# Time-warping costs in four skewed column blocks on 16 partitions

**Profiler page.** One profiled execution on the slowest core, in us unless ns is written; L12 is line 12 of the kernel. 1 busy time (PEld: TensorE's weight loads), 2 busy tenths in 40 slices (PEclk: granted clock), 3 DMA queues, 4 the chain that ended last, 5 costly groups with the idle time before them and its releaser, 6 DMA issues. The chain is left out here.

```text
span 1843.2 us, 28292 instructions
## 1 busy us (share of the span) xinstructions
PE 1327.6 (72%) x9558; PEld 794.7 (43%) x9558; DVE 1107.6 (60%) x2156; ACT 922.3 (50%) x1528; POOL 362.2 (20%) x527
## 2 busy tenths in 40 slices
PE   2699999999910004588865999994588885619997
PEld 2365666666600003444534666663322223513443
DVE  2598989999658378867743111118888873332334
ACT  1487878888510004666641444434577773313333
POOL 3276767767500002100000000003100000000000
PEclk9799999999965556899985999997799996658998
DMA  4222212112000400000000000000000000020000
GB/s 140 57 72 59 68 53 68 67 55 71 18 9 0 17 1 6 1 2 2 2 3 24 12 23 11 23 0 2 1 1 1 1 1 12 2 65 2 0 0 23
DMA packets 39664, 44.93 MB, mean 24 GB/s; under 512 B 8712, under 2 KB 35184, under 8 KB 39120
## 3 DMA queue, kind: packets, MB, share of 16 engines
q1 hardware_dynamic: 37824, 43.09, 8.9%
q10 hardware_dynamic: 1728, 0.36, 0.1%
HBM read 40.68 MB, written 1.70 MB: 23 GB/s over the span
## 5 line engine op out<-in xcount | busy, mean ns | idle before, releaser
L1510 ACT ACTIVATE softmax_probs<-bank 128x512 f32<-128x512 f32 (+1 forms) x448 | 231.8, 570 | 128.2 <-PE bank L1417 68.5
L1474 DVE TENSOR_REDUCE softmax_neg_max<-bank 128x2 f32<-128x1024 f32 (+1 forms) x192 | 218.6, 1175 | 59.6 <-PE bank L1373 34.2
L1797 DVE SCALAR_TENSOR_TENSOR X<-bank,experts_gates,X 128x128 f32<-128x128 f32 x128 | 36.1, 344 | 200.2 <-PE bank L1749 200.2
L1778 ACT ACTIVATE moe_hidden<-bank,moe_b_expert 128x512 f32<-128x512 f32 x128 | 87.9, 687 | 135.0 <-PE bank L1741 135.0
L822 DVE SCALAR_TENSOR_TENSOR units_convolved<-bank,ssm_taps,units_convolved 128x509 f32<-128x509 f32 x192 | 143.1, 745 | 13.9 <-ACT units_convolved L732 8.9
L1244 POOL MEMSET attn_v<- 128x8192 f32 x2 | 13.8, 6924 | 669.1 <-POOLq L28 483.7
L1405 PE MATMUL bank<-attn_q_split,attn_k_split 64*128 64x512 bf16 (+3 forms) x512 | 102.6, 348 | 49.5 <-ACT softmax_probs L1510 25.9
L1741 PE MATMUL bank<-XT,moe_w 128*128 128x512 f32 x256 | 124.2, 621 | 1.7 <-DVE X L1790 1.7
L1431 PE MATMUL bank<-softmax_probs,attn_v 128*32 128x512 f32 (+3 forms) x1024 | 118.8, 536 | 6.6 <-ACT softmax_probs L1510 6.5
L1749 PEld LDWEIGHTS bank<-moe_w,moe_hidden 128*128 128x128 f32 x1024 | 118.1, 192 | 11.5 <-issue 11.5
L912 POOL TENSOR_TENSOR units_c_decayed<-units_c_decayed,units_b_c_t 128x768 f32<-128x768 f32 x64 | 116.6, 1822 | 20.8 <-ACT units_b_c_t L745 20.8
(11 more groups left out here) (362 smaller groups left out, 2915.5 us busy)
## 6 DMA issues: line engine op xcount, KB each, us to landing
units_c_decayed<-scratch_cum_decay SPq DMA_DIRECT2D x64, 384.0 KB, 3.6
moe_w<-in_ffn_w_dram SPq DMA_DIRECT2D x16, 256.0 KB, 3.0
ssm_w_conv<-in_ssm_winT_dram SPq DMA_DIRECT2D x1, 1152.0 KB, 9.2
ssm_x_t<-in_ssm_xT_dram SPq DMA_DIRECT2D x4, 256.0 KB, 5.2
ssm_w_gate<-in_ssm_winT_dram SPq DMA_DIRECT2D x1, 1024.0 KB, 11.4
moe_w<-in_ffn_w_dram SPq DMA_DIRECT2D x1, 1024.0 KB, 4.8
out_dram<-X SPq DMA_DIRECT2D x4, 256.0 KB, 2.4
ssm_seg_stationary<-scratch_cum_parts SPq DMA_DIRECT2D x48, 8.0 KB
```

Source lines behind the costliest of these rows:

```text
L1474: ve.tensor_reduce(dst[:, :, two[0]], src, AX, ALU.max, negate=True).then_inc(s1_read, 1)
L1510: ac.activation(pt[:, kt % 2, i, two[0]:two[-1] + 1, q0:], ps[S2[n % RING_S]][:, 0:len(two) * w].rearrange("p (j q) -> p j q", q=w), ACT.E ...
L1778: ac.activation(hid[:, b % 2, f, :], ps[n % 2][:], ACT.Gelu, bias=b1e[:, par, f:f + 1]).then_inc(h_out, 1)
```

**Timings so far.**

- median of three runs: 1841.18 us (1840.08 to 1849.19)
- the profiled execution's own time: 1845.0 us
- span of the profile: 1843.2 us
- VectorE busy, whole span: 1107.6 us (60%)
- TensorE busy, whole span: 1327.6 us (72%)
- ScalarE busy, whole span: 922.3 us (50%)

**Computes.**

```python
def _dtw_cost(D):                       # D: 32 x 512 distances of one batch
    row0 = jnp.cumsum(D[0])
    def row_step(prev_row, d_row):
        first = d_row[0] + prev_row[0]
        def col_step(left, inp):
            d_ij, up, diag = inp
            r = d_ij + jnp.minimum(jnp.minimum(up, left), diag)
            return (r, r)
        _, rest = lax.scan(col_step, first, (d_row[1:], prev_row[1:], prev_row[:-1]))
...
def _align_one(small, large):           # 32 x 128 and 512 x 128
    D = _pairwise_euclidean(small, large)
    R = _dtw_cost(D)
    i_idx, j_idx, valid = _backtrack(R, T_small, T_large)
    contrib = small[i_idx] * valid[:, None].astype(small.dtype)
    expanded = jnp.zeros((T_large, d), dtype=small.dtype).at[j_idx].add(contrib)
    return expanded
...
x = _layernorm(x + _L0_xattn_ref(ctx_1024, x), axis=-1)
```

**Change tried.** The columns are cut into four blocks of 128. Block k of batch b lies on partition 4k + b and runs k steps behind, so that one step works on up to four rows of the table at once: 35 steps, unrolled. A shuffle across partitions hands the last column of each block to the block on its right, as the left neighbour and start value of the scan. The costs go back once, block by block, over two queues; the copy shifted by a row is made by a shuffle within each group of 32 partitions, and the first row's missing row above is put in by a maximum with a column that holds a large number there. The distances go out in 16 transfers over two queues, after GpSimd has set their tile to zero. The entry rows get a tile of their own and are fetched and waited for in two halves, the half needed first going first.

```diff
@@ -954,6 +954,12 @@
 
     X, XT, ps, ones = K["X"], K["XT"], K["ps"], K["ones"]
     W = SEQ + 1
+    BLOCKS = 4
+    BLOCK = SEQ // BLOCKS
+    LANES, SHUFFLED = BLOCKS * NB, 32
+    STEPS = CTX + BLOCKS - 1
+    from_left = [i + LANES if i < NB else i - NB if i < LANES else i for i in range(SHUFFLED)]
+    from_above = [CTX - 1] + list(range(CTX - 1))
     with Stage(nc, "dtw") as s:
         ctx = s.sb("ctx", [P, P])
         ctxT = s.sb("ctx_t", [P, P])
@@ -961,9 +967,12 @@
         csq = s.sb("ctx_squares", [P, P])
         aa = s.sb("ctx_norms", [P, 1])
         dist = s.sb("distances", [P, SEQ])
-        drow = s.sb("distance_rows", [NB, CTX, SEQ])
-        R = s.sb("costs", [NB, CTX + 1, W])
-        m = s.sb("best_above", [NB, SEQ])
+        drow = s.sb("distance_rows", [LANES, STEPS, BLOCK])
+        R = s.sb("costs", [SHUFFLED, STEPS + 1, BLOCK + 1])
+        m = s.sb("best_above", [LANES, BLOCK])
+        lane = s.sb("lane", [LANES, 1], mybir.dt.int32)
+        top = s.sb("first_rows", [P, 1])
+        left0 = s.sb("left_of_first_row", [LANES, 1])
         own = s.sb("costs_here", [P, W])
         above = s.sb("costs_above", [P, W])
         iota_i = s.sb("iota_i", [P, SEQ], mybir.dt.int32)
@@ -974,40 +983,62 @@
         stop = s.sb("stop", [P, SEQ])
         enter = s.sb("next_entry", [P, SEQ])
         first = s.sb("first_cell", [P, SEQ])
-        erow = drow
+        erow = s.sb("entry_rows", [NB, CTX, SEQ])
         H = s.sb("entries", [NB, CTX])
         junk = s.sb("junk", [P, SEQ])
         hcol = s.sb("entry", [P, 1])
         ecol = s.sb("exit", [P, 1])
         path = s.sb("path", [P, SEQ])
-        loaded, iotas, squared, ab, dist_sq, rooted, moved, mins, rows, back, vec, moved2, looked, moved3, spread = (
+        loaded, iotas, squared, ab, dist_sq, rooted, moved, mins, rows, back, vec, zeroed, framed, marked, passed, looked, moved3, spread = (
             s.sem(n) for n in ("loaded", "iotas", "squared", "products", "dist_sq", "rooted", "moved", "mins", "rows",
-                               "back", "vec", "moved2", "looked", "moved3", "spread"))
+                               "back", "vec", "zeroed", "framed", "marked", "passed", "looked", "moved3", "spread"))
+        moved2 = [s.sem(f"moved2_{h}") for h in range(2)]
         block = s.block()
+
+        def to_lane(queue, k, b):
+            queue.dma_start(drow[k * NB + b:k * NB + b + 1, k:k + CTX, :].rearrange("o i j -> o (i j)"),
+                            dist[b * CTX:(b + 1) * CTX, k * BLOCK:(k + 1) * BLOCK]).then_inc(moved, 16)
+
+        def from_lane(queue, k, b):
+            queue.dma_start(own[b * CTX:(b + 1) * CTX, 1 + k * BLOCK:1 + (k + 1) * BLOCK],
+                            R[k * NB + b:k * NB + b + 1, k + 1:k + 1 + CTX, 1:]).then_inc(back, 16)
 
         @block.sync
         def _(sp):
             sp.dma_start(ctx[:], ctx_rows).then_inc(loaded, 16)
             sp.dma_start(ctxT[:], ctx_t).then_inc(loaded, 16)
             sp.wait_ge(rooted, 1)
-            for b in range(NB):
-                sp.dma_start(drow[b:b + 1].rearrange("o i j -> o (i j)"), dist[b * CTX:(b + 1) * CTX, :]).then_inc(moved, 16)
-            sp.wait_ge(rows, CTX)
-            for b in range(NB):
-                part = slice(b * CTX, (b + 1) * CTX)
-                sp.dma_start(own[part, :], R[b:b + 1, 1:, :]).then_inc(back, 16)
-                sp.dma_start(above[part, :], R[b:b + 1, 0:CTX, :]).then_inc(back, 16)
+            sp.wait_ge(zeroed, 1)
+            for k in range(BLOCKS):
+                for b in range(0, NB, 2):
+                    to_lane(sp, k, b)
+            sp.wait_ge(framed, 1)
+            for k in range(BLOCKS):
+                sp.wait_ge(rows, k + CTX)
+                for b in range(0, NB, 2):
+                    from_lane(sp, k, b)
             sp.wait_ge(vec, 8)
-            for b in range(NB):
-                sp.dma_start(erow[b:b + 1].rearrange("o i j -> o (i j)"), enter[b * CTX:(b + 1) * CTX, :]).then_inc(moved2, 16)
+            for h in range(1, -1, -1):
+                for b in range(NB):
+                    lo = b * CTX + h * CTX // 2
+                    sp.dma_start(erow[b:b + 1, h * CTX // 2:(h + 1) * CTX // 2, :].rearrange("o i j -> o (i j)"),
+                                 enter[lo:lo + CTX // 2, :]).then_inc(moved2[h], 16)
             sp.wait_ge(looked, CTX)
             for b in range(NB):
                 sp.dma_start(hcol[b * CTX:(b + 1) * CTX, :], H[b:b + 1, :].unsqueeze(2)).then_inc(moved3, 16)
 
         @block.gpsimd
         def _(g):
+            g.memset(drow[:], 0.0).then_inc(zeroed, 1)
+            g.memset(top[:], 0.0).then_inc(marked, 1)
+            g.wait_ge(marked, 1)
+            for b in range(NB):
+                g.memset(top[b * CTX:b * CTX + 1, :], BIG).then_inc(marked, 1)
+            g.iota(lane[:], [[1, 1]], base=0, channel_multiplier=1).then_inc(iotas, 1)
+            g.wait_ge(iotas, 1)
+            g.tensor_scalar(left0[:], lane[:], float(NB), BIG, ALU.is_ge, ALU.mult).then_inc(iotas, 1)
             g.iota(iota_i[:], [[1, SEQ]], base=0, channel_multiplier=0).then_inc(iotas, 1)
-            g.wait_ge(iotas, 1)
+            g.wait_ge(iotas, 3)
             g.tensor_copy(iota[:], iota_i[:]).then_inc(iotas, 1)
 
         @block.tensor
@@ -1034,50 +1065,67 @@
             ac.activation(csq[:], ctx[:], ACT.Square, accum_out=aa[:]).then_inc(squared, 1)
             ac.wait_ge(dist_sq, 1)
             ac.activation(dist[:], dist[:], ACT.Sqrt).then_inc(rooted, 1)
+            ac.wait_ge(rooted, 1)
+            ac.wait_ge(zeroed, 1)
+            for k in range(BLOCKS):
+                for b in range(1, NB, 2):
+                    to_lane(ac, k, b)
+            ac.wait_ge(framed, 1)
+            for k in range(BLOCKS):
+                ac.wait_ge(rows, k + CTX)
+                for b in range(1, NB, 2):
+                    from_lane(ac, k, b)
 
         @block.vector
         def _(ve):
             ve.wait_ge(loaded, 32)
             ve.tensor_scalar(ctxT[:], ctxT[:], -2.0, None, ALU.mult).then_inc(squared, 1)
             ve.memset(R[:, 0, :], BIG).then_inc(vec, 1)
-            ve.memset(R[:, 1:, 0:1], BIG).then_inc(vec, 1)
+            ve.memset(R[:, 1:, BLOCK:BLOCK + 1], BIG).then_inc(vec, 1)
+            ve.memset(own[:, 0:1], BIG).then_inc(framed, 1)
+            ve.memset(above[:, 0:1], BIG).then_inc(mins, 1)
             ve.wait_ge(vec, 2)
             ve.wait_ge(ab, 1)
             ve.tensor_scalar(dist[:], ps[0][:], aa[:], 0.0, ALU.add, ALU.max).then_inc(dist_sq, 1)
-            ve.wait_ge(moved, 16 * NB)
-
-            def row(i, initial):
+            ve.wait_ge(moved, 16 * NB * BLOCKS)
+
+            for i in range(STEPS):
                 ve.wait_ge(rows, i)
-                ve.tensor_tensor(m[:], R[:, i, 1:W], R[:, i, 0:SEQ], ALU.min).then_inc(mins, 1)
-                ve.wait_ge(mins, i + 1)
-                ve.tensor_tensor_scan(R[:, i + 1, 1:W], m[:], drow[:, i, :], initial, ALU.min, ALU.add).then_inc(rows, 1)
-
-            row(0, 0.0)
-            with ve.Fori(1, CTX) as i:
-                row(i, BIG)
-
-            ve.wait_ge(back, 32 * NB)
+                ve.tensor_tensor(m[:], R[0:LANES, i, 1:], R[0:LANES, i, 0:BLOCK], ALU.min).then_inc(mins, 1)
+                ve.stream_shuffle(R[:, i + 1, 0:1], R[:, i, BLOCK:BLOCK + 1], from_left).then_inc(passed, 1)
+                ve.wait_ge(mins, i + 2)
+                ve.wait_ge(passed, i + 1)
+                if i == 0:
+                    ve.wait_ge(iotas, 2)
+                ve.tensor_tensor_scan(R[0:LANES, i + 1, 1:], m[:], drow[:, i, :], R[0:LANES, i + 1, 0:1] if i else left0[:],
+                                      ALU.min, ALU.add).then_inc(rows, 1)
+
+            ve.wait_ge(back, 16 * NB * BLOCKS)
+            ve.stream_shuffle(above[:, 1:], own[:, 1:], from_above).then_inc(passed, 1)
+            ve.wait_ge(passed, STEPS + 1)
+            ve.wait_ge(marked, 1 + NB)
             cd, cu, cl = above[:, 0:SEQ], above[:, 1:W], own[:, 0:SEQ]
-            ve.tensor_tensor(junk[:], cu, cl, ALU.min).then_inc(vec, 1)
-            ve.tensor_tensor(ul[:], cu, cl, ALU.is_le).then_inc(vec, 1)
+            ve.scalar_tensor_tensor(junk[:], cu, top[:], cl, ALU.max, ALU.min).then_inc(vec, 1)
+            ve.scalar_tensor_tensor(ul[:], cu, top[:], cl, ALU.max, ALU.is_le).then_inc(vec, 1)
             ve.wait_ge(vec, 4)
-            ve.tensor_tensor(diag[:], cd, junk[:], ALU.is_le).then_inc(vec, 1)
+            ve.scalar_tensor_tensor(diag[:], cd, top[:], junk[:], ALU.max, ALU.is_le).then_inc(vec, 1)
             ve.wait_ge(vec, 5)
             ve.tensor_tensor(stop[:], ul[:], diag[:], ALU.max).then_inc(vec, 1)
-            ve.wait_ge(iotas, 2)
+            ve.wait_ge(iotas, 4)
             ve.tensor_tensor(enter[:], iota[:], diag[:], ALU.subtract).then_inc(vec, 1)
             ve.wait_ge(vec, 7)
             ve.tensor_scalar(left[:], stop[:], -1.0, 1.0, ALU.mult, ALU.add).then_inc(mins, 1)
```

(7 more changed lines are left out.)

**Effect.** The edit saved 3.0% of the run time.

| | before | after |
|---|---|---|
| median of four runs each, us | 1841.28 (1840.08 to 1849.19) | 1787.66 (1786.4 to 1788.97) |
| ratio of times | 1 | 0.970 (95% interval 0.9672 to 0.9728) |
| the profiled execution's own time, us | 1845.0 | 1788.45 |
| span of the profile, us | 1843.2 | 1786.7 |
| VectorE busy, us | 1107.6 | 1077.8 |

A forecast was written before the change was run, and what follows sets the result against it. It took VectorE's chain of steps, with nothing beside it, as the bound where the change acts. Savings of 40 + 14 + 4 + 1 - 1 = 58 us gave 1783 us; with a dearer shuffle 1785 us, range 1770 to 1803 us.

The forecast's parts named there:

- The main cause: Steps of the cost table, with nothing beside VectorE: about 74 us become 34 us, 40 us saved.
- the copy back: Costs back to 128 partitions: one copy over two queues, started three steps early, about 7 us exposed, 14 us saved.
- the entries: Wait for the entry rows, now by halves: of 10.27 us some 4 us go.
- the distances: Distances leaving in 16 transfers of 512-byte pieces over two queues: 12.11 us before, 1 us saved.
- a dearer shuffle: Shuffle of one column in each step: 0.17 us taken, 0.5 us at worst; total 1785 us instead of 1783.
- One step of the costs: Step of 128 columns: minimum 0.29 us, scan 0.41, shuffle 0.17, gaps 0.1; 0.97 us in all.
- the gaps of its new step: Between operations of a new step: 0.1 us allowed, because the unrolled look-up has almost no gap apart from its DMA wait.
- The shifted copy by shuffle and the three-operand forms: Row-shifted costs made by shuffle, and three-operand forms: about 1 us added.
- a transfer cost of some 83 ns per piece: Transfers each way: 512 pieces add about 31 and 21 us; with 0.5 us shuffle about 1848 us; chance of slower 0.02.

**Why the prediction was right, and where its terms were off.**

The forecast was 1785 us, with a range of 1770 to 1803 us; 1787.66 us were measured. The main cause is the one that it named. The costs of the table are a chain of operations on VectorE with nothing beside it, and 40.1 of the 55.6 us by which the stage became shorter are these steps: 32 rows of 512 columns took 73.9 us, 35 steps of 128 columns take 33.8 us.

That the total came so near is in part luck. The savings were to add up to 58 us, and the stage shows 55.6 us because misses of either sign partly cancelled: the copy back gave 1.6 us more than forecast, the entries 2.0 us and the distances 0.5 us less, and a cost of 1.5 us was missing. The sum itself led to 1783 us; the 2 us put on top were for a dearer shuffle, which did not come.

- **One step of the costs: 0.97 us forecast, 0.97 us measured.** The parts were off by little and cancelled: the scan takes 0.47 us and not 0.41, the shuffle 0.14 us and not 0.17 (and nothing like the 0.5 us feared), the minimum 0.28 us and not 0.29. That columns set the step was shown with two blocks of 256 columns: minimum 414 ns, scan 739 ns, steps 45.1 us.
- **What the forecast did not take apart.** It said that the time of the rows goes with their 512 columns. A part of it did not: with the loop alone written out, the operations kept their lengths, the gaps between them fell from 0.43 to about 0.07 us a row, and the rows took 62.7 us. So 11.2 us of the 40 belong to the loop and 28.9 us to the narrow blocks. The 40 us came out right all the same, because the forecast took the gaps of its new step from the look-up, a chain that was written out already.
- **The costs brought back to 128 partitions: 14 us of saving forecast, 15.6 us measured.** About 7 us of wait were to stay exposed; 5.8 us do. With the shifted copy again made by transfers, the wait was 15.1 us, so one copy less is worth 9.3 us of wait; whether by its bytes or by its 16 transfers was not told apart. With all transfers held until the last step it was 8.7 us, so the overlap is worth 3.0 us. The 3.3 us left would be the two queues and the spread over more partitions; that was not tried alone.
- **The shifted copy by shuffle and the three-operand forms: 1 us of cost forecast, 0.95 us measured.**
- **The entries by halves: 4 us of saving forecast, 2.0 us measured.** This is the term that was mis-sized. Its 4 us are near what a half alone gives; it had no term for the second half, which was issued right behind the first and held it up: the first half landed 9.4 us after its issue. With the second half held back it landed after 6.4 us, and the wait fell by another 3.0 us, to 5.3 us against 10.3 before the change.
- **The cost that was missing: 1.5 us.** GpSimd now fills the distance tile with zeros early in the stage, and VectorE's scaling of the context, 0.23 us before, took 1.64 us and ended with the fill; with a fill of 7.13 us it took 4.84 us, and with the fill started later 0.23 us again. That the fill held VectorE is shown; 1.1 of the 1.5 us came back in the last case. The rest is not the fill's: with the loop alone written out, which adds no fill, the stretch took 8.0 us, against 7.7 us in the profile before and 8.1 us with the fill started later. The Trainium skill, "SBUF — State Buffer", section "Who interferes with whom", says that GpSimd and a VectorE operation in a mode that uses two ports share one pair of ports, and that the one that comes second is blocked for the whole instruction; the three durations agree with this.
- **The distances brought to the partitions of the steps: 1 us of saving forecast, 0.45 us measured,** though they leave in four times as many transfers over two queues.

The way to a slower kernel that the prediction named was a transfer cost of some 83 ns per piece, where a piece is one contiguous run of bytes, with about 1848 us. That sum kept the 14 and 1 us of saving that such a cost would take away; without them it is some 15 us higher. The cost is out: the same 256 KB of distances took 11.4 us as 128 pieces, 10.8 us as 256 and 11.0 us as 512. The Trainium skill, "DMA: Bandwidth & Descriptors", section "Why small descriptors are slow (HBM only)", says that transfers within SBUF are spared the penalty of small pieces; for these sizes the traces agree.

Between the profiles the rest of the program differs by 0.9 us in all (2.6 us less ahead of the stage, 1.7 us more behind it); the change touches nothing there.

**What to carry to other kernels.**

A recurrence whose steps are short rows on few partitions can be cut into column blocks that run skewed on more partitions, as long as the hand-over between blocks is cheap: here the shuffle takes 0.14 us a step, while the minimum and the scan together fell from 1.89 to 0.75 us. Write the loop out first and measure it alone, since 11.2 of the 40.1 us that the steps gained were the loop's. When a transfer is split so that its first half is used early, try holding the second half until the first has landed (3.0 us here, in one execution), and look at what the other engines do in the same microsecond when a fill is added to GpSimd.

**What the runs showed of the hardware.**

Transfers from 128 partitions into a few took the same time, whatever their number: 256 KB took 10.8 to 11.4 us from the first issue to the release of VectorE, into 4, 8 or 16 partitions, over one queue or two, about 24 GB/s. The Trainium skill, "SBUF — State Buffer", section "Door 1: The DMA port swizzle (why `[64,N]` ≈ `[32,N]`)", gives 27.6 GB/s for partitions 0 to 3 and 104 GB/s for 0 to 15, both for 1 MiB. The 4 partitions before the change come near the first (256 KB in 11.4 us, 23 GB/s), and the 16 after it, in transfers that each fill one partition, stay far below the second. But such a count holds the issuing and the landing too, and neither figure is shown to be the limit here.

The packets of these transfers are over long before the data counts as landed. The DMA view of the stretch from 527 to 539 us before the change, and then from 526 to 537.1 us after it, each in 40 equal slices:

```profile
DMA  0000170809995999396101000000000000000000
GB/s 0 0 0 0 41 171 7 205 14 191 27 61 14 41 34 27 7 21 14 0 0 0 0 0 0 0 0 0 0 0 0 0 0 0 0 0 0 0 0 0
...
DMA  0000121222212122221212200000000000000000
GB/s 0 0 0 0 26 57 35 59 59 57 57 35 57 30 61 57 57 59 39 59 30 57 54 0 0 0 0 0 0 0 0 0 0 0 0 0 0 0 0 0
```

Before the change the records have all the packets within some 4.5 us (528.2 to 532.7), about 58 GB/s into 4 partitions, and VectorE is released at 538.6 us. After it the last packet is in the 23rd slice, at about 532.4 us, and VectorE is released at 537.0 us; there the two queues issued until 531.4 us. In the copy back, from few partitions into 128, no such tail shows: the packets go on to about 576.3 us and the release is at 576.6. What fills the 5.9 and 4.6 us was not tried.
